# First FFN: GpSimd normalises the last y tile of each row; mix_lo moves behind the last ig

### Which function is being tuned?

```python
x = x + 0.5 * ffn(layernorm(x))        # first FFN
x = x + attn(layernorm(x))             # shifts, k, v, r, a decayed scan over positions
x = x + 0.5 * ffn(layernorm(x))        # second FFN, same weights

def ffn(x):                            # recurrent over the 8 rows
    for xt in x:
        f = sigmoid(xt @ wf.T + c @ uf.T + bf)
        i = sigmoid(xt @ wi.T + c @ ui.T + bi)
        g = tanh(xt @ wc.T + c @ uc.T + bc)
        c = f * c + i * g
    return tanh(x @ wo.T + c @ uo.T + bo)

def layernorm(x):
    return (x - mean) / sqrt(var + 1e-5)
```

### Which lines change?

GpSimd takes tile 3 of y for rows 2 to 7: `y0_rest` stands in its queue behind the scalars of that row and ahead of the second-half ig. ScalarE's `y0` makes tiles 0 to 2 and signals. The transposes of a row also wait for the new semaphore. `mix_lo` runs in GpSimd's slot 7, behind the last ig, instead of slot 6.

```diff
+Y0_POOL = 1
...
 # ScalarE, y0
-                normalise(y_rows[:, par], X[:, t], 0, par, 1, 3, "y0", tiles)
+                normalise(y_rows[:, par], X[:, t], 0, par, 1, 3, "y0", tiles, shared=True)
...
 # ScalarE, slot0, second half
-                        y0(t + 2, par)
+                        y0(t + 2, par, range(NT - Y0_POOL))
...
 # GpSimd
+            def y0_rest(t, par):
+                if t >= T:
+                    return
+                wait(pool, "sc0", t)
+                wait(pool, "t0", t - 1)
+                for n in range(NT - Y0_POOL, NT):
+                    i = g_e.tensor_scalar(y_rows[:, par, n], X[:, t, n], sc[:, 0, par, 1, n:n + 1],
+                                          sc[:, 0, par, 3, n:n + 1], ALU.mult, ALU.add)
+                i.then_inc(s("y0_rest"), 1)
...
 # GpSimd, mix_part
-                if t == 6:
+                if t == T - 1:
                     pool.wait_ge(s("mix_hi"), 1)
                     g_e.tensor_tensor(flat(mix_lo[:]), flat(mix[:]), flat(mix_hi[:]).bitcast(F32),
                                       ALU.subtract).then_inc(s("mix_lo"), 1)
...
 # GpSimd, slot0
                     if hf == 0:
                         sc0(t + 2, t % 2)
+                        y0_rest(t + 2, t % 2)
...
 # TensorE, t0
                     wait(pe, "y0", t)
+                    wait(pe, "y0_rest", t - 1)
                     wait(pe, "x0_lo", t)
```

### What does the profiler show before the change?

The page is one execution under the profiler, slowest core; times in us unless marked ns, Lnnn a source line. Parts: engine busy times, 40 slices in busy tenths (PEclk is TensorE's granted clock), DMA queues, the critical chain, the costliest instruction groups (busy, mean ns, idle before and its releaser), DMA issues.

```text
span 167.6 us, 2920 instructions
## 1 busy us (share of the span) xinstructions
PE 154.6 (92%) x859; PEld 123.9 (74%) x859; DVE 135.2 (81%) x388; ACT 112.9 (67%) x231; POOL 107.5 (64%) x204
## 2 busy tenths in 40 slices
PE   6979899999999799889999999999999999998990
PEld 2669898998887677468788787787687775866780
DVE  2989999987988668799979789899696795955683
ACT  3577888988645693579769686796785925533660
POOL 1895587667735696968888979979889494410000
PEclk9999999999999999999999999999999999999999
DMA  5940000000000000000000000000000000000058
GB/s 175 345 169 2 4 2 0 2 4 0 0 0 6 0 0 0 0 0 0 6 0 0 2 0 4 2 0 0 0 0 0 4 2 0 2 0 0 4 198 303
DMA packets 2897, 5.18 MB, mean 31 GB/s; under 512 B 449, under 2 KB 449, under 8 KB 2881
## 3 DMA queue, kind: packets, MB, share of 16 engines
q1 hardware_dynamic: 2592, 4.72, 7.8%
q10 hardware_dynamic: 288, 0.27, 0.5%
HBM read 2.89 MB, written 2.10 MB: 30 GB/s over the span
## 4 chain that ended last, share of the span: by engine, by line
PE 54%; POOL 19%; DVE 11%; issue 10%; DMA 2%; ACT 1%; DVEq 0%; POOLq 0%
PE bank L859 11%; PE bank L860 10%; PE bank L861 10%; PE bank L865 7%; POOL ig L457 5%; POOL sc L396 4%; PE bank L1092 4%; PE bank L1132 3%; PE bank L1129 3%; PE bank L1130 3%; POOL sc L365 2%; DVE X L849 2%; DMA X<-x 2%; POOL mix L436 1%; DVE x L685 1%
## 5 line engine op out<-in xcount | busy, mean ns | idle before, releaser
L173 ACT ACTIVATE y_rows<-X,sc 128x128 f32<-128x128 f32 x52 | 21.6, 484 | 14.1 <-POOL sc L367 10.6
L859 PE MATMUL bank<-c_hi,wc_hi 128*128 128x256 f32 (+1 forms) x68 | 22.8, 336 | 0.2 <-DVE c_lo L667 0.2
L860 PE MATMUL bank<-c_hi,wc_lo 128*128 128x256 f32 (+1 forms) x68 | 21.8, 320 | 0.0
L861 PE MATMUL bank<-c_lo,wc_hi 128*128 128x256 f32 (+1 forms) x68 | 21.7, 319 | 0.0
L472 POOL TENSOR_SCALAR res<-x,sc 128x128 f32<-128x128 f32 x32 | 21.0, 668 | 0.2 <-POOL sc L377 0.2
L859 PE MATMUL bank<-a_hi,mix_hi 128*128 128x512 f32 (+1 forms) x52 | 20.0, 385 | 0.3 <-DVE a_lo L719 0.3
L860 PE MATMUL bank<-a_hi,mix_lo 128*128 128x512 f32 (+1 forms) x52 | 19.7, 379 | 0.0
L861 PE MATMUL bank<-a_lo,mix_hi 128*128 128x512 f32 (+1 forms) x52 | 19.6, 378 | 0.0
L365 POOL TENSOR_TENSOR sc<-sc,minus_half 128x4 f32<-128x4 f32 (+1 forms) x16 | 18.1, 1130 | 1.3
L457 POOL TENSOR_TENSOR ig<-gate 128x256 f32<-128x256 f32 x16 | 11.9, 742 | 10.3 <-ACT gate L222 9.1
L222 ACT ACTIVATE gate<-bank,v_cols 128x256 f32<-128x256 f32 x42 | 16.6, 468 | 2.3 <-PE bank L861 2.3
(11 more groups left out here) (152 smaller groups left out, 435.2 us busy)
## 6 DMA issues: line engine op xcount, KB each, us to landing
X<-x SPq DMA_DIRECT2D x8, 256.0 KB, 5.0
out<-X SPq DMA_DIRECT2D x8, 256.0 KB, 2.2
w_t<-weights SPq DMA_DIRECT2D x2, 256.0 KB, 4.9
w_t<-weights ACTq DMA_DIRECT2D x1, 256.0 KB, 3.9
v_cols<-vectors ACTq DMA_DIRECT2D x1, 5.5 KB, 2.9
```

What stands on the lines that cost most here:

```text
L173: i = sc_e.activation(dst[:, n], src[:, n], ACT.Identity, scale=sc[:, ln, par, scale_at, n:n + 1], bias=sc[:, ln, par, bias_at, n:n + 1])
L859: t_e.matmul(dst, w_hi, r_hi, start=start, stop=False, skip_group_check=shared)
L860: t_e.matmul(dst, w_lo, r_hi, start=False, stop=False, skip_group_check=shared)
L861: return t_e.matmul(dst, w_hi, r_lo, start=False, stop=stop, skip_group_check=shared)
```

### How long did it take before?

| | |
|---|---|
| median of 3 runs | 170.15 us (170.05 to 171.29) |
| the profiled execution's own time | 169.38 us |
| its span | 167.6 us |
| busy TensorE (matmul) | 154.6 us, 92% |
| busy VectorE | 135.2 us, 81% |
| busy ScalarE | 112.9 us, 67% |
| busy GpSimd | 107.5 us, 64% |
| granted TensorE clock | 0.999 |
| ScalarE, y_rows, one 128x128 tile (L173) | mean 484 ns, 52 of them |
| GpSimd, ig, 128x256 (L457) | mean 742 ns, 16 of them |
| GpSimd, residual, one 128x128 tile with two scalar columns (L472) | mean 668 ns, 32 of them |

### What was expected?

A 5.17 us ScalarE-GpSimd ring bounds rows; after the change, a two-row ring at 5.1 a row. Four or five rows at 0.08 us plus about 0.3 head start sum to 0.5 us: 169.6 us, range 168.5 to 170.7.

### Faster or slower?

The changed kernel takes 168.18 us (median of 20 runs, 167.72 to 170.03) where the kernel before takes 169.94 on the same chip. The span of the profiled execution falls from 167.6 to 166.3 us.

The account below looks back on a forecast made before the run.

Parts of the forecast that it names:

- this ring: First FFN, GpSimd and ScalarE: sets 5.17 us a row; one ScalarE tile fewer cuts about 0.39 us, to 4.78.
- the new tile delays the second-half ig: GpSimd, first FFN: the new tile stands between the scalars and the second-half ig, costing 0.75 to 0.8 us with hand-over.
- VectorE consumes this ig at once: VectorE, first FFN: takes up the second-half ig at 29.51 without delay, so a later ig would hold it up.
- two-row ring: First FFN, through the second-half ig, VectorE, TensorE and gates: about 9.4 us for two rows, 10.2 with the tile.
- the tile's price: GpSimd, first FFN: one y tile takes 0.75 to 0.8 us with hand-over, from 0.82 each and a residual average of 0.67.
- VectorE busy without a gap: VectorE from the second-half c at 29.51 to the next first-half c at 32.04: no wait, counted as 2.47 us.
- the predicted 10.2 us for two rows: First FFN: about 9.4 us from second-half ig around two rows, 10.2 with the GpSimd tile, 5.1 a row.
- 0.08 us: First FFN: gain of each of the four or five rows with statistics in VectorE's queue.
- mix_lo delayed nothing: GpSimd: in its old place the ig behind it waited for its gates anyway; behind the last ig it fills idle time.
- a head start of 0.3 us: Start of the first FFN: a one-time gain of about 0.3 us besides the gains per row.
- the last rows even: End of the first FFN: the last rows, without statistics, keep a little more gain or lose it again.

### Why the prediction held in direction and was less than half of the gain

The forecast was 169.6 us, 0.5 us below the 170.15 measured first; the kernel gained about 1.2 us by the ratio and 1.3 by the traces.

**Main cause.** Before the change a row took 5.17 us, set by a ring: GpSimd's scalars, four y tiles on ScalarE (1.55 us), two gates, the first-half ig, the next scalars. With three tiles (1.18 us) this ring falls to about 4.8 us. That ScalarE's relief brings the gain is shown by a run that left all four tiles on ScalarE and put an extra tile on GpSimd: rows stayed at 5.16 us and the time at 1.001 of before. With ScalarE relieved, rows took 4.94 us and the kernel 0.9928 of its time.

**What kept the rest.** The prediction said that the new tile delays the second-half ig, that VectorE consumes this ig at once, and that a ring of two rows through it becomes the new limit. The first two are in the trace: the ig is 0.59 us later behind the scalars, and VectorE's c starts 0.10 us after it. The two-row ring can be read off the trace with 9.89 us, 4.95 a row, but so can a ring of one row, below, and the runs don't show that the two-row ring held the rows. With the tile moved behind the second-half ig, rows fell to 4.81 us, and with the tile left out to 4.80: its place is what cost the rest. Leaving out 0.4 us of VectorE's statistics right ahead of the second-half c changed nothing (4.94 us; VectorE then waited 0.42 us for the ig), so VectorE was not full. TensorE, busy for 4.93 of 4.94 us, wasn't either: the same matmuls fitted into 4.81.

**The step that was mis-sized: the tile's price.** The prediction took 0.75 to 0.8 us with the hand-over, from two tiles at 0.82 us each and a group mean of 668 ns. Here it took 0.45 us and delayed the ig by 0.59. The group mean hid two kinds of tile: the 32 residual tiles of the kernel before have a median of 453 ns and a maximum of 1463. Why the two tiles at the start, of another form (they subtract and then multiply), took 0.82 us each isn't settled. One set of four residual tiles beside VectorE's scan:

```profile
59.97 3.29 POOL L472 TENSOR_SCALAR res<-x,sc 128x128 f32<-128x128 f32 x4 [0.18 <-POOL sc L377]
```

```profile
60.18 0.69 DVE L779 TENSOR_TENSOR kv<-bank,k_sb 128x512 f32<-128x512 f32 x1 [2.34 <-ACT k_sb L295]
60.91 1.23 DVE L782 TENSOR_TENSOR_SCAN s_sb<-decay,kv 128x512 f32<-128x512 f32 x1
62.24 0.69 DVE L695 TENSOR_TENSOR a_lo<-a,a_hi 128x512 fp32r<-128x512 f32 x1
```

and another set beside operations that take one of their inputs from PSUM, or have only one:

```profile
70.80 1.81 POOL L472 TENSOR_SCALAR res<-x,sc 128x128 f32<-128x128 f32 x4
```

```profile
70.86 0.72 DVE L565 TENSOR_SCALAR y_rows<-X,sc 128x128 f32<-128x128 f32 x2 [1.12 <-POOL sc L367]
71.50 0.68 DVE L685 SCALAR_TENSOR_TENSOR x<-bank,X 128x512 f32<-128x512 f32 x1
```

The Trainium skill, page "SBUF — State Buffer", section "Who interferes with whom", says that a VectorE instruction with two SBUF inputs contends with a GpSimd instruction that reads SBUF, and that one with at most one SBUF input, outside the 2-port modes, does not. The traces agree: the four tiles took 3.29 us beside the scan and a_lo, which read two SBUF tensors each, and in the first FFN, where c, c_lo, x_lo and f*c have a PSUM operand (`bank`) and the statistics have one input, the six new tiles took 447 to 454 ns.

A smaller slip lies in the same sum. The prediction called VectorE busy without a gap from the second-half c to the next first-half c, 2.47 us. In the kernel before that is 2.53 us (29.51 to 32.04), and it holds a wait: the first-half c starts 0.10 us after its ig ends (31.20 + 0.74 = 31.94). Packed, the piece took 2.38. With this and the delay of 0.59, the predicted 10.2 us for two rows becomes 9.9. A middle row then gains 0.2 us, not 0.08.

**A ring that the prediction did not have.** The aggregated statistics that GpSimd's scalars wait for stand behind the second-half c in VectorE's queue. So there is also a ring of one row: second-half ig, c, aggregation, scalars, tile, second-half ig. It takes 4.95 us as well, by luck for the prediction: the miss does not show in its sum. When the two-row ring was shortened by leaving out 0.4 us of statistics ahead of the first-half c, rows stayed at 4.94 us, and the scalars waited 0.26 us for the aggregation.

**The step that was wrong: mix_lo.** The prediction said that mix_lo delayed nothing in its old place. At the old pace that is so: the ig behind it started 4.31 us after the first-half ig of the row before, and with four tiles on ScalarE and mix_lo behind the last ig it was 4.30. But the rows were about to get shorter. With mix_lo alone put back into the changed kernel, 1.84 us of it had to fit into the 1.36 us between two ig; the first-half ig of the last row came 0.41 us late. The last second-half ig was not late, but the products behind the last row were, because TensorE waited for the first half's c_lo, and 0.33 us of the delay were left when the second stage normalised its second row (`z_rows`). From the very first ig to that point the kernel before takes 47.5 us (10.48 to 58.01), the changed one 46.2 (10.62 to 56.84), and with mix_lo back 46.6 (10.48 to 57.04). So of 1.3 us gained there, about 0.3 is owed to mix_lo's new place, and 1.0 to the y tile.

**The ends of the stage.** The prediction gave the first row a head start of 0.3 us and called the last rows even. They gave 0.40 at the start, 0.36 in the row behind the last statistics, and took back 0.13 in the last. The sum of all this, 1.3 us, stands against 0.5 predicted; the range of 168.5 to 170.7, set around a time before of 170.15, holds 0.9928 of that (168.9) but the median of 168.18, measured where the kernel before ran at 169.94, lies below it.

### What carries over to other kernels?

When work moves to an engine between two of its steps, look for who consumes the step behind it: here the moved tile's 0.45 us were free, and only its place ahead of the second-half ig cost 0.13 us a row. A gapless queue, and a chain of waits that runs through it alone, don't show that the engine is full: take work away directly ahead of a suspected wait and see whether the row gets shorter. Judge each part of a change at the pace that the kernel will have after it: mix_lo's old place was free at 5.17 us a row and cost 0.3 us at 4.95. Read an operation's median and extremes, and what runs beside it, before a group mean becomes its price.

### What did the runs show of the hardware?

GpSimd's time for one and the same operation depends on VectorE's neighbour: pow on 128x4 takes 1.01 us, and 1.91 us beside the scan (68.63 in the kernel before); a 128x128 tile with two scalar columns takes from 442 to 1463 ns. The start of an execution also varies more than the change is worth: the second row's first-half ig began between 15.35 and 17.64 us in the profiles of the eight kernels. In the run without the fourth tile TensorE's granted clock fell ahead of it:

```profile
PEclk9959999999999999999999999999999999999998
```

Its third slice is at 0.5. From 9 to 12 us the granted clock was 0.50, the lower of the two levels (1.2 GHz), and from the first row's first-half ig to the second's it took 5.64 us (10.61 to 16.25) instead of the changed kernel's 4.86. TensorE had been running since 1.55 us, with waits of 0.54 us at most. The run without statistics ahead of the first-half c shows the same clock from 11 to 13 us (the ig at 16.82). The two latest starts, 17.39 and 17.64, come from traces whose clock is at 1.00 all through that stretch. Yet in all four runs the three second-half matmuls on x_lo took 0.84 us, where they took 0.52 in the changed kernel:

```profile
10.27 0.52 PE L938 MATMUL bank<-x_lo,wx_hi 128*128 128x256 f32 x3
```

```profile
11.91 0.84 PE L938 MATMUL bank<-x_lo,wx_hi 128*128 128x256 f32 x3
```

The second line is of the run with the start at 17.39, which had the new tile behind the second-half ig. So slow matmuls go with every late start, and why the clock shows in only two of the traces is open.
